# A two-layer graph network on one core: new order of the first stage and of the softmax joins, and the second dense bias folded into a norm's shift

**Profile.** One profiled execution on the slowest core, in us unless ns is written; L12 is line 12 of the kernel. 1 busy time (PEld: TensorE's weight loads), 2 busy tenths in 40 slices (PEclk: granted clock), 3 DMA queues, 4 the chain that ended last, 5 costly groups with the idle time before them and its releaser, 6 DMA issues. The chain is left out here.

```text
span 2869.6 us, 33925 instructions
## 1 busy us (share of the span) xinstructions
PE 2073.7 (72%) x10866; PEld 1475.7 (51%) x10866; DVE 1741.2 (61%) x3338; ACT 846.3 (29%) x1616; POOL 2061.4 (72%) x2011
## 2 busy tenths in 40 slices
PE   1777777774788878878888847986587778598770
PEld 1555555553566666656565635664354555254450
DVE  5778788878544444444444413554678679988840
ACT  0322222221333334333333313443221224032230
POOL 7777766672577777777777777777777468647776
PEclk9999999987888888888888867897798876898875
DMA  3232222212111111111111111112111001001100
GB/s 65 70 85 71 78 75 76 75 43 69 28 42 34 45 46 46 43 47 37 51 34 40 37 29 24 38 38 49 23 28 23 19 21 31 22 26 33 39 11 10
DMA packets 116371, 121.98 MB, mean 43 GB/s; under 512 B 50963, under 2 KB 81846, under 8 KB 116221
## 3 DMA queue, kind: packets, MB, share of 16 engines
q1 hardware_dynamic: 52223, 91.69, 9.9%
q0 software_dynamic: 64000, 28.40, 6.5%
HBM read 60.15 MB, written 64.31 MB: 43 GB/s over the span
## 5 line engine op out<-in xcount | busy, mean ns | idle before, releaser
L465 POOL DMA_INDIRECT ring<-in_x,index x800 | 814.7, 1018 | 287.0 <-issue 244.6
L1291 DVE TENSOR_REDUCE var<-sq 125x16 f32<-125x512 f32 x325 | 221.7, 682 | 634.9 <-ACT sq L968 633.8
L516 POOL DMA_INDIRECT out_rows<-region,scatter_to x400 | 424.3, 1061 | 204.8 <-issue 121.9
L489 POOL DMA_INDIRECT x_table<-region,index_out x400 | 406.2, 1016 | 182.0 <-issue 121.6
L465 POOL DMA_INDIRECT ring<-x_table,index x400 | 413.1, 1033 | 125.6 <-issue 125.6
L968 ACT ACTIVATE sq<-C 125x512 f32<-125x512 f32 x300 | 178.7, 596 | 825.9 <-PE C L584 414.2
L572 PE MATMUL V<-xT,w_q 128*128 128x500 f32 x600 | 363.0, 742 | 27.0 <-ACT xT L960 26.1
L606 PE MATMUL V<-region,hT 128*125 128x288 f32 x800 | 245.5, 422 | 140.1 <-DVE region L1386 140.1
L548 PE MATMUL C<-center,xT 128*125 128x128 f32 x1400 | 215.0, 303 | 98.6 <-ACT xT L960 62.3
L584 PE MATMUL C<-w_c,hid 128*125 128x32 f32 x2400 | 273.3, 273 | 0.0
L584 PEld LDWEIGHTS C<-w_c,hid 128*125 128x125 f32 x2400 | 273.1, 192 | 0.0
(11 more groups left out here) (255 smaller groups left out, 3112.7 us busy)
## 6 DMA issues: line engine op xcount, KB each, us to landing
ring<-in_x,index POOLq DMA_INDIRECT x800, 2.9
nodes<-in_x SPq DMA_DIRECT2D x25, 500.0 KB
x_table<-nodes SPq DMA_DIRECT2D x25, 500.0 KB
x_plain<-nodes SPq DMA_DIRECT2D x25, 500.0 KB
nodes<-x_plain SPq DMA_DIRECT2D x50, 250.0 KB
out_rows<-nodes SPq DMA_DIRECT2D x50, 250.0 KB
x_table<-region,index_out POOLq DMA_INDIRECT x400, 2.2
ring<-x_table,index POOLq DMA_INDIRECT x400, 2.4
```

Of the source, the lines that this page charges most:

```text
L465: pool.indirect_dma_start(out=ring[0:ROWS, j, s * F:(s + 1) * F], out_offset=None, in_=table, in_offset=bass.IndirectOffsetOnAxis(ap=index ...
L489: pool.indirect_dma_start(out=x1_table[:, :], out_offset=bass.IndirectOffsetOnAxis(ap=index_out[0:ROWS, j, s:s + 1], axis=0), in_=rows_out ...
L516: pool.indirect_dma_start(out=out[:, :], out_offset=bass.IndirectOffsetOnAxis(ap=scatter_to[0:ROWS, e:e + 1], axis=0), in_=diff[0:ROWS, e ...
L1291: v.tensor_reduce(unit(var, k), slots(squares(k)), AX.X, ALU.add).then_inc(var_ready, 1)
```

**Starting point.**

| | us |
|---|---|
| median of 3 runs | 2879.7 (2877.05 to 2882.88) |
| the profiled execution's own time | 2871.43 |
| its span in the profile | 2869.6 |
| TensorE matmul busy | 2073.7 (72%) |
| VectorE busy | 1741.2 (61%) |
| ScalarE busy | 846.3 (29%) |
| GpSimd busy | 2061.4 (72%) |

**Reference program.**

```python
# layer 1: spline convolution (L0), 9 kernel points, 2-dimensional edge attributes
h = maximum(layernorm(x), 0)
messages = einsum('ek,ei,kio->eo', basis(edge_attr_2), h[src], weight)
x = x + segment_mean(messages, dst) + h @ root_w.T + root_b
# layer 2: graph attention (L1), 8 heads, with self loops, then a feed-forward block
h = maximum(layernorm(x), 0)
a = gat_conv(h, src, dst)          # softmax over each dst's edges, mean over heads, + bias_gat
n = layernorm(a + h) * g1 + be1
f = relu(n @ w1 + b1) @ w2 + b2
x = x + layernorm(f + n) * g2 + be2
```

**Change tried.** Four things. TensorE, ScalarE and VectorE do the work of a first-stage wave in another order. The steps of the first softmax join come earlier within waves 10 to 13 of the third stage, and its last step (dividing by the denominators) is done block by block: block 0 in wave 13, block 1 in wave 17. The scan that closes a block of logits moves from the start of a wave to its middle or end. `b2` is added to `be1`, the shift of the first norm, whose result feeds both the dense product and the residual; its effect on the dense product, `b2 @ w1`, is subtracted from `b1` at start, and the product of `ones` with the row of `b2` in `back_product` is gone.

```diff
-N_BOOT = 6 * 4 + 2 + 2 + 2 + 3
+N_BOOT = 7 * 4 + 2 + 2 + 2 + 1 + 1
...
+                load(cols[q, 4:5], b2.rearrange("(f a) -> f a", a=1))
...
+            mm(V[3][:, 256 + GF:257 + GF], w1_q[:, 0, :], cols[:, 4:5], start=True, stop=True)
...
 # TensorE, back_product
-                mm(C[bank][0:P, :], ones[:, 0:P], bias_row[:, 1, :], start=True, stop=True, skip_group_check=True)
                 for g in range(G):
-                    mm(C[bank][0:P, g * GF:(g + 1) * GF], nT[:, g * P:(g + 1) * P], center[:, :], start=False, stop=True, skip_group_check=True)
+                    mm(C[bank][0:P, g * GF:(g + 1) * GF], nT[:, g * P:(g + 1) * P], center[:, :], start=g == 0, stop=True, skip_group_check=True)
...
 # TensorE, a_wave
                 rows_T(0); rows_T(1)
                 weigh(0, 0)
                 t = center_rows(0)
-                weigh(0, 1, 2, 3)
-                centred(0, t); dense(1)
-                weigh(1, 0)
+                dense(1)
+                weigh(0, 1, 2)
+                centred(0, t)
+                t_1 = center_rows(1)
+                weigh(0, 3); weigh(1, 0, 1, 2, 3); weigh(2, 0)
                 rows_T(2)
-                weigh(1, 1, 2, 3)
-                t = center_rows(1)
-                weigh(2, 0)
-                centred(1, t); dense(2)
-                weigh(2, 1, 2)
-                t = center_rows(2)
-                weigh(2, 3); weigh(3, 0)
-                centred(2, t)
-                weigh(3, 1, 2, 3)
+                t_2 = center_rows(2)
+                centred(1, t_1)
+                weigh(2, 1)
+                dense(2)
+                weigh(2, 2, 3); weigh(3, 0, 1, 2, 3)
+                centred(2, t_2)
...
 # TensorE, third stage
-                    if c == 0:
-                        pe.wait_ge(softmax_done, 1)
+                    if c % NJ == 0:
+                        pe.wait_ge(softmax_done, c // NJ + 1)
...
 # ScalarE, a_wave
                 if h: evac(hT[:, HE[jh], :]); evac(hT[:, 1, :]); root(2)
-                if x: evac(xT[:, 0, :]); square(0)
-                if h: evac(nodes[0:P, jh, 0:W], rows=P, width=W); evac(hT[:, 2, :])
-                if x: root(0); evac(xT[:, 1, :]); square(1)
+                if x: evac(xT[:, 0, :])
+                if h: evac(nodes[0:P, jh, 0:W], rows=P, width=W)
+                if x: square(0); root(0); evac(xT[:, 1, :])
+                if h: evac(hT[:, 2, :])
+                if x: square(1); evac(xT[:, 2, :]); root(1)
...
-                if x: root(1); evac(xT[:, 2, :]); square(2)
+                if x: square(2)
...
 # VectorE, start
+            v.tensor_tensor(cols[:, 0:1], cols[:, 0:1], V[3][:, 256 + GF:257 + GF], ALU.subtract)
+            v.tensor_tensor(cols[:, 2:3], cols[:, 2:3], cols[:, 4:5], ALU.add)
...
 # VectorE, a_wave
                 if back: products_of(0)
                 if x: at = spread(0)
                 if back: products_of(1); sum_of()
-                if x: relu_rows(0, at); at = spread(1)
-                if back: products_of(2); sum_of()
-                if x: relu_rows(1, at)
+                if x: relu_rows(0, at)
+                if back: sum_of(); products_of(2)
+                if x: at = spread(1)
                 if back: products_of(3)
-                if x: at = spread(2)
-                if back: sum_of()
+                if x: relu_rows(1, at); at = spread(2)
+                if back: sum_of(); sum_of()
                 if x: relu_rows(2, at)
-                if back: sum_of()
...
 # VectorE, third stage (the join's steps moved from the wave's end to here, or to the end of its values)
+            def block_weights(b):
+                weights(b, 1, 0, b, EARLY)
+                slots_b = slice(b * SE, (b + 1) * SE)
+                v.tensor_tensor(alpha_open[0:P, slots_b, :], slots_of(beta, b, 1), open_end[0:P, slots_b].unsqueeze(2).to_broadcast([P, SE, H]),
+                                ALU.mult).then_inc(softmax_done, 1)
+            def first_softmax(w):
...
+                if w == JOIN_AT + 3:
+                    join_slots(denom_of(EARLY), 0, EARLY, ALU.add, FIRST_JOIN[1])
+                    block_weights(0)
+                if w == X_FROM + 3:
+                    block_weights(1)
...
                 if "n1" in at: relu_rows(1, spread(1))
+                if not x: first_softmax(w)
...
                     if at["x"] % NJ == NJ - 1:
                         x_tail(at["x"] // NJ)
+                    first_softmax(w)
```

More of the change, by code:

```diff
@@ L209, in gnn_program @@
         ones = sb("ones", [128, 128])
-        bias_row = sb("bias_row", [128, 2, W])
+        bias_row = sb("bias_row", [128, 1, W])
         g2_b = sb("g2_b", [128, F]); be2_b = sb("be2_b", [128, F])
@@ L335, in _ @@
                 load((g2_b, be2_b)[k][0:P, :], v.rearrange("(a f) -> a f", a=1).to_broadcast([P, F]))
-            for k, v in enumerate((bias_gat, b2)):
-                load(bias_row[0:1, k, 0:F], v.rearrange("(a f) -> a f", a=1))
+            load(bias_row[0:1, 0, 0:F], bias_gat.rearrange("(a f) -> a f", a=1))
             load(nodes[P:P + 1, :, :].rearrange("a j (s f) -> a (j s) f", f=F),
@@ L1365, in make_weights @@
                 v.tensor_tensor(w2_c[:, :], w2_c[:, :], m1.to_broadcast([128, F]), ALU.subtract)
[L1366 to L1373, removed]
+                m2 = hrow[0:1, 3, 301:302]
+                step(v.tensor_reduce(m2, bias_row[0:1, 0, 0:F], AX.X, ALU.add))
+                step(v.tensor_scalar(m2, m2, 1.0 / F, None, ALU.mult))
+                step(v.tensor_tensor(bias_row[0:1, 0, 0:F], bias_row[0:1, 0, 0:F], m2.to_broadcast([1, F]), ALU.subtract))
+                v.tensor_copy(bias_row[0:1, 0, F:W].rearrange("p (s f) -> p s f", f=F),
+                              bias_row[0:1, 0, 0:F].unsqueeze(1).to_broadcast([1, CE - 1, F]))
             def a_wave(x, cv):
@@ L1659, in y_finish @@
                 dve.sem_inc(rows_used, 1)
+            def block_weights(b):
[4 more added lines that the diff above has]
+            def first_softmax(w):
+                b, j = divmod(w, NJ)
+                if w > 0 and j == 0:
+                    ended = bass.ds((b - 1) * SE, SE)
+                    for h in range(H):
+                        i = v.tensor_tensor_scan(heads_of(self_logit)[:, ended, h], cont[0:P, ended], heads_of(beta)[:, ended, h], 0.0, ALU.mult, ALU.max)
+                    step(i)
+                if w == JOIN_AT:
+                    for k in range(NJ):
+                        dve.wait_ge(rows_landed[k], NB * DMAS)
+                        dve.wait_ge(x1_saved[k], 16 * NB)
+                    for k in range(2):
+                        dve.wait_ge(base_saved[k], 16 * NB * (3 - k))
+                    to_segments(slots_of(self_logit, 0, EARLY), 0, EARLY)
+                if w == JOIN_AT + 1:
+                    join_slots(slots_of(self_logit, 0, EARLY), 0, EARLY, ALU.max, FIRST_JOIN[0])
+                    below_max(0, EARLY)
+                if w == JOIN_AT + 2:
+                    denominators(0, EARLY, 0)
+                if w == JOIN_AT + 3:
[3 more added lines that the diff above has]
+                    block_weights(1)
             def d_wave(w):
@@ L1669, in d_wave @@
                     logits_src(w - 1)
[L1670 to L1674, removed]
                 if "n2" in at or "y2" in at: norm["2"] = spread(2)
```

**After the run.** Faster: a run takes 3.6% less time than it did.

The kernel with the change takes 2778.44 us (median of 8 runs, 2772.55 to 2782.57), the kernel before beside it 2879.44 us (8 runs). The ratio is 0.9644, with a 95% interval of 0.9632 to 0.9657: 101 us faster. The prediction was 2812 us, and the lower end of its range 2780 us.

A forecast was written before the change was run, and what follows sets the result against it. It took VectorE to bound the first stage, GpSimd the second and the last 325 us, with TensorE waiting for the softmax in the third. 2879.7 - 50 - 15 - 4 = 2811 us; it predicted 2812 us, between 2780 and 2852 us.

The forecast's parts named there:

- the new order gives 2 us for 25 waves, 50 us: First stage: reordering cuts VectorE's idle gaps, a wave going from 20.4 to about 18.2 us; 50 us in all.
- The second stage starts only when VectorE is through with the first, so the gain reaches the second stage: Start of second stage: GpSimd waits 60.4 us for its first scatter, so it starts earlier by the first stage's gain.
- The second stage lasts as long, and its 35 missing bias products buy nothing: Second stage: GpSimd's pace, 1.30 us per gather or scatter, sets its length; removing products of 1.19 us each gains nothing.
- the joins give 15 us of it: Third stage: earlier, split softmax joins recover 15 us of TensorE's 20.4 us standstill, as engines lag behind the gathers there.
- Some ten bias products before the output scatters run without a break, 4 us: Before the last scatters run unbroken: some ten bias products removed from a busy TensorE give 4 us.
- Behind the last break nothing can gain: End of the kernel: GpSimd's scatters fill the last 325 us, so no gain is possible there.
- The strongest way to the other side: First stage: late TensorE makes VectorE wait 1 us a wave longer; without join gains 2905 us; slower given chance 0.07.
- both old gaps: First-stage wave: VectorE's two kinds of idle gap, for a late square and a late value product, about 3.7 us.
- the three terms: Predicted gains: 50 us from the first stage's order, 15 us from the joins, 4 us from late bias products.

**Why the prediction had the direction right and the size too small.**

**The cause of the measured outcome.** The change makes the kernel 101 us faster, and most of that is the first stage's new order, which takes out idle time of VectorE (3.7 to 1.45 us in a plain wave of that stage). With the order alone in the kernel before, it took 2804.8 us against 2884.9; the second stage's first scatter came 76 us earlier, and the second stage did not get longer. The softmax joins, with the moved scan, add 27.8 us (2777.0 us with order and joins). The bias part adds nothing that the times can tell from zero on top of these (2778.4 us with all three): it gains 9 to 11 us in the third and last stages and loses 12 to 20 us in the second. The predicted gain of 68 us was too small because its terms were; the loss that the prediction did not see took back a part of the difference, which is luck: with a product kept in the second stage the kernel took 2766.3 us, further from the predicted 2812.

**"VectorE stands still for 3.7 us in a wave; the new order gives 2 us for 25 waves, 50 us": right mechanism, mis-sized, and the largest miss.** It measured 78 us. The wave was laid out at 18.2 us, because the fourth value product should come 1 us late; it measured 17.6 us, with that product 0.96 us late in the wave shown. So the layout was too long elsewhere: it is longer than any engine's work, as TensorE is busy for 17.2 us of a wave and VectorE for 16.2 us before and 15.75 after. Its gain of 2.2 us was then rounded down to 2. Plain waves gained 2.6 to 2.8 us, 2.2 us of it VectorE's gaps and 0.5 us VectorE's busy time, and those in which VectorE also scans a block gained more: five waves took 106.0 to 108.4 us instead of 122.9, 2.9 to 3.4 us a wave. One reading of the step is off: between the second root of a wave and its use there stand four multiplications of VectorE (1.75 us), not four reductions.

**"The second stage starts only when VectorE is through with the first, so the gain reaches the second stage": right.** GpSimd's first scatter moved by 78.1 us. Its wait of 60.4 us before that scatter became 21.1 us, and 42 us of waits for indices in the first stage vanished. GpSimd's gathers of the first stage now run without a wait but for the step between two of them, so I estimate that a still faster first stage could gain these 21 us at most.

**"The second stage lasts as long, and its 35 missing bias products buy nothing": this step failed.** They cost. A removed product was counted as time saved only, and GpSimd's pace was taken for a bound with room to spare. Without the product TensorE goes from an idle stretch nearly straight into 32 small products, and more of these run at the lower clock: 5.25 us for the 32 on average in this stage, 3.68 us with the product (in one half turn the granted clock over them is 0.61, and 1.00 with the product). A round of ten half turns takes 201.4 us instead of 194.6. In the last round GpSimd only scatters and catches up, and so waits 21.7 us for rows: 975.0 us between first and last scatter instead of 956.1. The changed kernel with a product of zeros put back in that place, in that stage alone, took 2766.3 us; with the same product behind the small ones it took 2812.0 us.

The slack that hid a part of this stands in TensorE's timeline before, at the border to the third stage, where it is idle for 35 us until the first gather is there:

```profile
1681.27 3.58 PE L584 MATMUL C<-w_c,hid 128*125 128x32 f32 x32
1719.91 1.07 PE L533 MATMUL T<-ident,ring 125*128 125x125 f32 x4 [35.07 <-issue]
```

**"TensorE stands still for 20.4 us until the joined softmax is there; the joins give 15 us of it": too small.** They gave 27.8 us together with the moved scan, and the wait is gone. Only the one wait that the profile names was priced. VectorE's shorter steps and their earlier places in waves 11 to 13 drew those waves together as well: wave 14 came 37.0 us earlier, and some 8 us of that went back when the second block's share came.

**"Some ten bias products before the output scatters run without a break, 4 us": too small, and miscounted.** In the kernel before 26 products of the third and last stages stand before that break. With them left out of the third and last stages, and a product kept in the second, the kernel went from 2777.0 to 2766.3 us, 10.7 us.

**"Behind the last break nothing can gain": right.** 326 us before and after.

**The strongest way to the other side**, that the dense product ahead of the fourth value product makes VectorE wait longer than both old gaps, did not happen: its idle time in a wave fell from 3.7 to 1.45 us.

In sum the three terms were 28, 13 and 7 us too small, and a loss of 12 to 20 us was left out: 2811 - 48 + 12 to 20 gives 2775 to 2783 us. The measured 2778.4 us lies 1.6 us below the range.

**What to carry to other kernels.**

Work taken off TensorE ahead of a run of narrow matmuls can cost more than it saves: look at the granted clock over those matmuls, not at busy time. Price a new order by laying out a whole wave, the irregular ones too, and for a step that gets shorter or earlier count more than the one wait that the profile names. An engine paced by another has slack only until the other's last round, so look at what the pacing engine does there.

**What the runs showed of the hardware.**

In the half turn shown, a product of 512 columns and 1.1 us in front of 32 products of 32 columns left TensorE's granted clock at 1.00 over them (3.58 us). Without it the clock over them was 0.61 (5.67 us), after the same 1.77 us of idle time, and it fell while TensorE was busy without a break. Over the second stage the 32 took 3.68 us on average with the product and 5.25 us without. Whether the clock answers to the idle stretch before them, to their small width or to both together was not separated. Half the columns kept a part of it (4.50 us on average). The same product behind the small ones did not help them (5.67 us on average) and in the half turn shown itself ran at the low level, 2.05 us. A product of zeros served as well as one with the bias (3.68 us in both).
